# More zero matmuls before the first keys, and three small loads issued from ScalarE's queue, in a recommender kernel with attention over histories

**Profiler page.** One profiled execution on the slowest core, in us unless ns is written; L12 is line 12 of the kernel. 1 busy time (PEld: TensorE's weight loads), 2 busy tenths in 40 slices (PEclk: granted clock), 3 DMA queues, 4 the chain that ended last, 5 costly groups with the idle time before them and its releaser, 6 DMA issues.

```text
span 220.2 us, 6280 instructions
## 1 busy us (share of the span) xinstructions
PE 206.5 (94%) x2110; PEld 81.1 (37%) x2110; DVE 174.7 (79%) x1087; ACT 103.7 (47%) x302; POOL 62.5 (28%) x112
## 2 busy tenths in 40 slices
PE   6899999999999999999999999999999998976593
PEld 2432333334343433333434343343434433423321
DVE  0327665897979797979797998979797979798970
ACT  2025545355546363645555453555463635552423
POOL 8903014060606050413224150606060503322000
PEclk9999999999999999999999999999999999999955
DMA  5999999696969797887969696969697870000000
GB/s 172 374 422 419 419 308 323 253 315 225 336 216 328 255 307 277 277 319 265 320 222 326 231 324 255 315 227 338 208 343 244 290 293 4 0 3 0 4 0 0
DMA packets 10225, 53.72 MB, mean 244 GB/s; under 512 B 1105, under 2 KB 2001, under 8 KB 10194
## 3 DMA queue, kind: packets, MB, share of 16 engines
q1 hardware_dynamic: 10194, 53.32, 69.3%
HBM read 53.32 MB, written 0.00 MB: 242 GB/s over the span
## 4 chain that ended last, share of the span: by engine, by line
PE 87%; DVE 5%; DMA 2%; issue 2%; ACT 2%; SPq 1%; DVEq 0%; ACTq 0%
PE hist_ps L388 43%; PE key_ps L401 24%; PE score_ps L412 10%; PE attn_ps L430 5%; DVE scratch L533 3%; DMA history<-history_dram 2%; DVE kept L520 1%; PE score_ps L462 1%; PE score_ps L457 1%; PE score_ps L454 1%; ACT x L320 1%; ACT hidden L300 0%; PE attn_ps L370 0%; PE key_ps L443 0%; PE hist_ps L430 0%
## 5 line engine op out<-in xcount | busy, mean ns | idle before, releaser
L300 ACT ACTIVATE hidden<-key_ps,query 128x200 f32<-128x200 f32 x256 | 88.6, 429 | 92.9 <-PE key_ps L401 92.9
L388 PE MATMUL hist_ps<-history,params 128*64 128x400 f32 x512 | 103.0, 523 | 2.5 <-DMA history<-history_dram 1.6
L520 DVE SCALAR_TENSOR_TENSOR kept<-item,lens,hist_ps 128x200 f32<-128x200 f32 x256 | 93.8, 418 | 13.9 <-PE hist_ps L388 13.9
L533 DVE CUSTOM_DVE_ANT_0 scratch<-attn_ps,kept 128x200 f32<-128x200 f32 x236 | 72.1, 362 | 17.6 <-PE attn_ps L430 17.6
L401 PE MATMUL key_ps<-kept,params 64*64 64x400 f32 x512 | 58.2, 523 | 2.2 <-ACT hidden L300 1.4
L388 PEld LDWEIGHTS hist_ps<-history,params 128*64 128x64 f32 x512 | 30.9, 138 | 43.7 <-issue 26.4
L254 POOL TENSOR_SCALAR attn<-weights,inv_sum 128x200 f32<-128x200 f32 x15 | 6.5, 435 | 122.2 <-DVE inv_sum L548 122.2
L401 PEld LDWEIGHTS key_ps<-kept,params 64*64 64x64 f32 x512 | 13.8, 132 | 42.6 <-issue 34.5
L412 PE MATMUL score_ps<-hidden,wv_rows 128*32 128x200 f32 x512 | 25.1, 336 | 0.0
L430 PE MATMUL attn_ps<-parts,spread 64*64 64x200 bf16 x472 | 21.2, 250 | 2.6 <-DVE parts L620 2.2
L430 PEld LDWEIGHTS attn_ps<-parts,spread 64*64 64x64 bf16 x472 | 13.3, 106 | 24.4 <-issue 15.9
(11 more groups left out here) (67 smaller groups left out, 57.8 us busy)
## 6 DMA issues: line engine op xcount, KB each, us to landing
history<-history_dram SPq DMA_DIRECT2D x63, 800.0 KB, 5.0
history<-history_dram SPq DMA_DIRECT2D x2, 400.0 KB, 4.9
candT<-candidates_dram SPq DMA_DIRECT2D x1, 256.0 KB, 5.4
params<-parameters_dram SPq DMA_DIRECT2D x1, 248.5 KB, 12.2
params<-parameters_dram SPq DMA_DIRECT2D x1, 226.5 KB, 2.5
lens_raw<-lengths_dram SPq DMA_DIRECT2D x1, 136.0 KB, 4.1
probability<-result SPq DMA_DIRECT2D x1, 2.0 KB
```

What stands on the lines that cost most here:

```text
L300: act.activation(hidden[:, g % HID_SLOTS, v, :], key_ps[:, v, at * SEQ:(at + 1) * SEQ], ACT.Relu, bias=query[:, 2 * g + v:2 * g + v + 1]). ...
L388: product = pe.matmul(hist_ps[64 * h:64 * h + 64, g % 2, 0:QCOLS], param("wi"), history[:, slot, h, 2 * at:2 * at + 2, :].rearrange("f p s ...
L520: dve.scalar_tensor_tensor(out=kept[:, g % KEPT_SLOTS, u, :], in0=item[:, :], scalar=pair_len[:, col:col + 1], in1=hist_ps[:, g % 2, u * S ...
L533: dve.tensor_tensor_reduce(scratch[:, at, v, :], banks[:, at, v * SEQ:(v + 1) * SEQ], kept[:, q % KEPT_SLOTS, v, :], 1.0, 0.0, ALU.mult, A ...
```

**Timings so far.**

| | before |
|---|---|
| median of 3 runs | 221.59 us (221.26 to 221.71) |
| the profiled execution | 222.31 us |
| its span, first to last instruction | 220.2 us |
| TensorE busy | 206.5 us (94% of the span) |
| VectorE busy | 174.7 us (79%) |
| ScalarE busy | 103.7 us (47%) |
| GpSimd busy | 62.5 us (28%) |
| granted TensorE clock, mean | 0.977 |

**Task.**

```
cand = candidate_features @ Wi + bi
hist = history_features @ Wi + bi
qh = cand @ Wq
kh = hist @ Wk
hidden = relu(qh[:, None, :] + kh)
scores = hidden @ Wv
scores = where(seq < history_length, scores, -1e9)
attn = softmax(scores, axis=1)
interest = einsum('bs,bse->be', attn, hist)
avg = sum(hist * mask) / lens
x = concatenate([interest, cand, avg])
x = relu(bn(x @ W1 + b1)); x = relu(bn(x @ W2 + b2)); x = relu(bn(x @ W3 + b3))
out = sigmoid(x @ Wo + bo)
```

**Change tried.** Three of SP's first eleven issues move to ScalarE, ahead of everything else that it does: early parameters, lengths, candidates, in this order. SP keeps the features and the late parameters. On TensorE six more zero matmuls follow the fold, and four more stand between `project(0)` and `project(1)` of unit 0.

```diff
+MORE_WARMUPS = 6
+GAP_WARMUPS = 4
...
             hist_quads = hist_dram[0, :, :].rearrange("f (h p s) -> f h p s", h=2, p=4)
-            sp.dma_start(params[:, 0:EARLY], params_dram[:, 0:EARLY]).then_inc(early_landed, 16)
             sp.dma_start(history[:, 0, :, 0:2, :], hist_quads[:, :, 0:2, :]).then_inc(first_quad_landed, 16)
-            sp.dma_start(lens_raw[:, :], lens_dram).then_inc(lens_landed, 16)
             sp.dma_start(history[:, 0, :, 2:4, :], hist_quads[:, :, 2:4, :]).then_inc(batch_landed[0], 16)
-            sp.dma_start(candT[:, :, :, :].rearrange("f h g v -> f (h g v)"), cand_dram).then_inc(cand_landed, 16)
...
+            act.dma_start(params[:, 0:EARLY], params_dram[:, 0:EARLY]).then_inc(early_landed, 16)
+            act.dma_start(lens_raw[:, :], lens_dram).then_inc(lens_landed, 16)
+            act.dma_start(candT[:, :, :, :].rearrange("f h g v -> f (h g v)"), cand_dram).then_inc(cand_landed, 16)
             act.wait_ge(bias_product, 1)
...
                       start=True, stop=True).then_inc(folded_product, 1)
+            for _ in range(MORE_WARMUPS):
+                keep_busy()
 
             for unit in range(UNITS):
                 project(2 * unit)
+                if unit == 0:
+                    for _ in range(GAP_WARMUPS):
+                        keep_busy()
                 project(2 * unit + 1)
```

**Effect.** Run time went down by 1.1%.

| | before | changed |
|---|---|---|
| median | 221.65 us (221.26 to 222.05, 4 runs) | 219.01 us (218.73 to 219.28, 4 runs) |
| ratio, 95% interval | | 0.9888 (0.9866 to 0.991) |
| the profiled execution | 222.31 us | 218.81 us |
| its span | 220.2 us | 216.9 us |
| TensorE busy | 206.5 us | 204.3 us |

A forecast was written before the change was run, and what follows sets the result against it. TensorE, busy throughout the steady part, was taken as the bound, so an earlier start carries through. The start's terms gave 2.1 us, 1.9 kept: 221.59 - 1.9 = 219.7 us, own range 218.7 to 221.0, with rivals to 221.6.

The forecast's parts named there:

- What bounds it: Whole kernel: TensorE is busy throughout the steady part, so an earlier start of unit 2's projection carries to the end.
- The parameters: Start: early parameters, now loaded beside the first quad, let the fold start at 4.1 us, bounds 3.9 and 5.2 to 5.7.
- even shares: Start: parameters and first quad split the DMA engines evenly, so the parameters land near 4.4 us.
- The second quad: Start: sharing with the candidates, it lands perhaps 0.5 us later than 7.8, before projection 1 is ready at 8.9.
- The clock's rise: Start: unbroken wide work from about 4.8 us on raises TensorE's clock to 2.4 GHz at 8.4 us.
- the queries: Start, after projection 1: 1.7 us instead of 2.70 at the higher clock, bounds 1.35 and 2.70.
- Projection 0's 1.35 at half clock: Start, after the six zero matmuls: projection 0 takes 1.35 us at half clock and ends at 8.15.
- The sum: Start's terms added: keys 0 end at 13.9 us against 15.97, 2.1 us earlier, of which 1.9 is kept.
- The end: Clock's fall between 208 and 212 us: may come one piece of work sooner or later, 0.8 us either way; nothing taken.
- A late rise: Rival at the start: the clock rises only near 12 us, gain 0.4 us, 221.2 us; chance 0.16.
- Zero operands that don't lift the clock: Rival at the start: the ten zero matmuls only add low-clock work, 1.7 us later, 223.3 us; chance 0.11.
- Gain lost at the end: Rival: the clock falls one piece sooner and the parameters are late, 221.5 us or a little slower; chance 0.06.

The follow-up runs named there:

- loads_only: Changed kernel without any of the ten new zero matmuls, keeping the three moved loads; 222.14 us, ratio 1.0131 to before.
- zeros_only: Kernel before with the ten zero matmuls added and the loads not moved; 218.78 us, ratio 0.9859 to before.
- after_again: The changed kernel itself, run again beside the follow-up kernels on one chip; 218.96 us, ratio 0.9879 to before.
- six_only: Changed kernel with the six zero matmuls after the fold, without the four between the first two projections; 219.31 us, ratio 0.9888 to before.
- gap_only: Changed kernel with only the four zero matmuls between the first two projections, without the six after the fold; 219.71 us, ratio 0.9883 to before.
- old_loads_all_zeros: Changed kernel with 24 more zero matmuls at the end and all loads back on SP as before; 217.37 us, ratio 0.981 to before.
- cand_on_sp: Changed kernel with the candidates' load back on SP's queue, behind the second quad; 218.11 us, ratio 0.9837 to before.
- cand_and_tail: Changed kernel with the candidates' load back on SP and 24 more zero matmuls at the end; 216.53 us, ratio 0.976 to before.
- lean_start: Changed kernel with candidates back on SP, 24 zero matmuls at the end, and three instead of six after the fold; 216.71 us, ratio 0.9781 to before.

**Why the prediction was right, and by how much.**

**What bounds it.** Right. A start 3.2 us earlier gave a span 3.3 us shorter, and between 25 and 170 us TensorE stayed busy to 99.7%.

**The parameters.** I took a fold at 4.1 for a price between an undisturbed landing and even shares. It started at 3.89: 2.6 us to landing against 2.5. Even shares did not happen: the parameters were hardly later, and the first quad beside them landed 4.0 us after its issue, against 4.5 before. The load that lost was the second quad. A slip besides: by the two rows, 415 KB up to 4.0 us and 207 GB/s, the even-share landing is 4.2, not 4.4.

**The second quad.** I priced it 0.5 us late and called it covered, since projection 1 would not be ready before 8.9. It was 0.3 us late in the changed kernel and 0.9 in loads_only, against a 7.8 that was itself late, and the cover was gone, because projection 1 was ready 1.4 us sooner than in my sum. It waited 0.65 us. Moving the candidates back removed the wait.

**The clock's rise.** Right in kind, wrong in time: near 5 us, not 8.4. I had required as much wide work as before from 4.8 us on and given the first eight zero matmuls and the fold no weight. The profiles show rises between 3.8 and 7.1 us in all kernels that have the eight and at least three of the ten new ones. This is the term that was mis-sized: unit 2 at 12.74 instead of 13.9, of which 0.8 us is projection 1's start (8.17 for 8.95) and 0.2 the queries (1.47 for 1.7). Projection 0's 1.35 at half clock was also too short, since projection 1 of the earlier trace rows took 1.53, but the clock was up by then and it took 0.83.

**The sum.** 2.1 us by the terms, 1.9 forecast, 3.2 to unit 2 in the profile, 2.6 between the medians. The profiled executions are 3.5 us apart, 0.9 more than the medians: that of before took longer than its median (222.31 against 221.65), that of the changed kernel less (218.81 against 219.01). That the time lies within the range is partly luck: the range had no term for an earlier rise, which brought unit 2 forward by 1.2 us more than the sum; its lower end was made of the queries, the fold and the end.

**The end.** I took nothing with 0.8 us either way. Both profiles indeed lose the clock at the same piece of work, L457 then and L460 now, near 210.0 and 206.4. But the end alone makes 2.9 us between the executions of zeros_only and after_again, over three times my bound: the clock can dip and come back, and fall for good some 6 us sooner in one than in the other.

**The rivals.** A late rise: in neither of the two profiles of the changed kernel. Zero operands that don't lift the clock: refuted by six_only and gap_only. Gain lost at the end: this is what single executions do (220.54 us is after_again's profiled one), not what the median does. What I had not among them is that the loads' half of the change works against the other half: it delays what the zero matmuls have made TensorE ready for.

**What to carry to other kernels.**

Matmuls on zeros paid here where they filled waits in which TensorE's clock stayed low or fell, and the last waits mattered nearly as much as the first: here ten at the start gave 2.6 us, 24 at the end 2.0 us more and runs that agree. When small loads move to another queue, look which load the first busy engine waits for next, because a transfer that nobody needs yet can delay it (8.1 us instead of 6.8 here); take the two halves of a change apart before keeping both. A single profile of a kernel whose clock is at the edge is one draw: compare start, middle and end separately.

**What the runs showed of the hardware that I had not expected.**

- The same kernel's clock rose at about 5.0 us in one execution and 6.8 in another, and the same work at the end took 1.7 us longer in the second. The kernel before ran between 217.47 and 223.16 us on one chip. Its fastest runs suggest that the clock may rise early there too; no trace of it shows that, but six_only's and gap_only's folds show a rise on the first eight zero matmuls, which it has as well.
- Small matmuls gained nearly as much as wide ones from the clock: the queries took 2.70 us at 1.2 GHz and 1.47 at 2.4 (0.54), unit 1 took 2.81 and 1.45 (0.52). I had taken 0.6 from the earlier trace rows.
- The time outside the span seems to depend on the queues. Execution minus span, as the median of each kernel's runs, is 2.0 to 2.2 us with no load on ScalarE's queue (before, zeros_only, old_loads_all_zeros), 2.0 with two (cand_on_sp, cand_and_tail, lean_start) and 1.8 to 1.9 with three (the changed kernel, loads_only and the rest). So three moved loads give back 0.1 to 0.3 us on the other side of the account. Single runs spread as much (1.8 to 2.2 in before alone), and why was not tried.
